# A table block loaded in 16 pieces beside its building, and dense products spread over the slots

## The chip, the cores and the metric

One core of a Trainium2 chip runs the whole program. The metric is the device time of one execution in microseconds, the median of several runs. Engines: TensorE (matmuls; PE in the profile, PEld its weight loads), VectorE (DVE), ScalarE (ACT), GpSimd (POOL) and SyncE (SP), which here does nothing but issue DMAs in order.

## What is computed

A chain of four graph layers over 6250 nodes with 128 features and 100000 edges. Only the first touches the change. It applies a linear map and then, three times, sums the rows of each node's sources (self loops excluded) and mixes:

```python
h = x @ W_pre + b_pre
loop_mask = (src != dst).astype(h.dtype)[:, None]
for l in range(L):                     # L = 3
    msgs = h[src] * loop_mask
    agg = jax.ops.segment_sum(msgs, dst, num_segments=N)
    x_neigh = agg @ W_conv[l] + b_conv[l]
    h = jnp.concatenate([x_neigh, h], axis=-1) @ W_upd[l] + b_upd[l]
    h = jax.nn.relu(h)
```

The other three layers come after it, from about 2000 us on, and are the same in both kernels.

## The kernel before

The sum over edges is done as a dense product with a count table A (for each destination row and each source, how many edges), built once and used in three passes (and once more in the last layer). Nodes are 49 blocks of 128 (BLOCKS). The table has 791 strips (STRIPS) of 8 destination rows; one strip is 128 x 392 fp16 numbers, 98 KB, 784 bytes in each of 128 partitions. Sixteen strips (SPB) make a block of the table; there are 50 of these (VB).

**Building.** A loop of 1184 slots (BSLOTS). In slot s VectorE makes two one-hots of 392 columns (line 1041; every fourth slot also line 1037), TensorE clears one column and adds two matmuls into one of four PSUM banks (lines 1753, 1757), ScalarE copies a bank into one of eight strip buffers (BODY = 8, line 1423, semaphore evacuated), and SyncE writes the buffer to the table A_d in DRAM (line 544, semaphores strip_out, one for each buffer). ScalarE waits for the write of eight slots before, TensorE for the evacuation, VectorE may be four slots ahead (HOTS). The rows come from a plan in SBUF, read into registers every eighth slot (line 454). Strip k is final in DRAM by slot k + 392 at the latest.

**First dense pass, beside the building.** All engines walk the same step counter s to LAST_STEP; what belongs to a block u of the table is placed at fixed offsets from FIRST_AT + 16 u. SyncE issues the load of block u in one piece, 1568 KB (line 534), at step 415 + 16 u, behind real_row (line 533, 32 KB, one row broadcast to all partitions); both count on a_in of the buffer u % 3 (ABLK). Line 530 waits for the products of block u - 3, which used the buffer. VectorE takes the self loops out of the block (unloop, line 962, two instructions, at FIRST_AT - 8 and - 6, after a wait for a_in). TensorE multiplies the block with the 49 source blocks (block_products, line 1722, 49 products of 384 columns): 12 or 13 products after each fourth slot. The sums, their split into three bf16 parts, new_product (lines 1732 and 1735) and next_product (line 1744) follow at later offsets.

**Passes two and three** have no building beside them: load_block, unloop_both and block_products in one go for each block.

The order on every engine is written out by hand; instructions of one engine run in that order. The lines that matter: constants 75 to 81; strips_in and load_at 398 to 404; load_block and SyncE's loop 522 to 549; unloop 955 to 962; block_products 1713 to 1724; TensorE's loop 1746 to 1772.

Of the kernel before, what the change touches and what calls it, by code (L numbers as in the profile page):

```python
# [28 lines left out]
P = 128  # L29
BLOCKS = -(-N // P)  # L30
# [21 lines left out]
LAYERS = 3  # L52
# [4 lines left out]
ES_TILES = -(-E // ES)  # L57
CHUNK = 2048
CUTS = -(-E // CHUNK) - 1
STRIP = 8  # L60
KEYS = BLOCKS * STRIP
STRIPS = (NP_ + CUTS) // STRIP + 1
VB = -(-STRIPS * STRIP // P)
SPB = P // STRIP
VB_COLS = [min(SPB, STRIPS - u * SPB) * STRIP for u in range(VB)]
BODY = 8
BSLOTS = -(-(ES_TILES + STRIPS + 1) // BODY) * BODY
# [7 lines left out]
HOTS = 4  # L75
ABUF = 4
ABLK = 3
FIRST_AT = 440
LAST_STEP = FIRST_AT + SPB * (VB + 2) - SPB + 26
AT_UNLOOP, AT_HOT = (-8, -6), -4  # L80
AT_S0, AT_S1, AT_S2, AT_TOP, AT_REST, AT_MID, AT_LOW = 20, 21, 22, 24, 29, 30, 35
# [57 lines left out]
def gnn(nc, io, out):  # L139
# [5 lines left out]
    with ctx:  # L145
        def sb(name, shape, dt=fp32):
            return ctx.enter_context(nc.sbuf_tensor(name, shape, dt))

        def sem(name):
            return ctx.enter_context(nc.semaphore(name))  # L150

        def dram(name, shape, dt=fp32):
            return nc.dram_tensor(name, shape, dt)


        A_d = dram("A_d", [P, A_ROWS, KEYS], fp16)
# [3 lines left out]
        real_d = dram("real_d", [VB, P], bf16)  # L160
# [20 lines left out]
        real_row = sb("real_row", [P, ABUF, P], bf16)  # L181
# [58 lines left out]
        strip_out = [sem(f"strip_out{b}") for b in range(BODY)]  # L240
        q_top, q_mid, q_low = sem("q_top"), sem("q_mid"), sem("q_low")
        a_in = [sem(f"a_in{b}") for b in range(ABUF)]
        agg_done, agg_summed, agg_top, agg_rest, agg_mid, agg_low = (sem(f"agg_{n}") for n in ("done", "summed", "top", "rest", "mid", "low"))
# [3 lines left out]
        ld_x2 = sem("ld_x2")  # L247
# [61 lines left out]
        rows_view = lambda p, w=D: pl[:, p, :].rearrange("p (b d) -> p b d", d=w)  # L309
# [72 lines left out]
        a_blk = [all_planes[:, b * (NP_ // 2):(b + 1) * (NP_ // 2)].bitcast(fp16).rearrange("p (v k) -> p v k", k=BLOCKS) for b in range(ABLK)]  # L382
# [12 lines left out]
        real_hot3 = rg[:, 768:768 + 4 * P].bitcast(bf16).rearrange("p (b n) -> p b n", b=4)  # L395
        agg_left3 = rg[:, 1280:1280 + 2 * P].rearrange("p (b n) -> p b n", b=2)

        def strips_in(u):

            return min((u + 1) * SPB + ES_TILES, BSLOTS - 1)  # L400

        def load_at(u):

            return strips_in(u) + BODY

        def dense_at(step, offset):

            d = step - FIRST_AT - offset
            return d // SPB if d >= 0 and d % SPB == 0 else None
# [42 lines left out]
        def steps_at(engine, at, n, top):  # L452

            return nc.values_load_multi_w_load_instructions(
                steps[0:1, at:at + n], engines=[engine], min_val=0, max_val=top,
                skip_runtime_bounds_check_because="the set-up takes banks modulo their number, and rows from the strips and the dummies")[1]
# [14 lines left out]
        def _(sp):  # L471
# [47 lines left out]
            sp.dma_start(real_d[:, :], realT).then_inc(st_plan, 16)  # L519


            def load_block(n):

                u = n % VB
                k = VB_COLS[u] // STRIP
                if n < VB:
                    for t in range(strips_in(u) - BODY + 1, strips_in(u) + 1):
                        sp.wait_ge(strip_out[t % BODY], 16 * (t // BODY + 2))
                if n >= ABLK:
                    sp.wait_ge(agg_done, n - ABLK + 1)  # L530
                if n == 2 * VB + ABUF:
                    sp.dma_start(rows_view(5), io["x"].rearrange("(b p) d -> p b d", p=P)).then_inc(ld_x2, 16)
                sp.dma_start(real_row[:, n % ABLK, :], real_d[u:u + 1, :].broadcast_to([P, P])).then_inc(a_in[n % ABLK], 16)
                sp.dma_start(a_blk[n % ABLK][:, 0:VB_COLS[u]].rearrange("p (g r) k -> p g (r k)", r=STRIP), A_d[:, u * SPB:u * SPB + k, :]).then_inc(a_in[n % ABLK], 16)

            sp.wait_ge(ld_row, 48)
            sp.wait_ge(st_plan, 64)
            loaded = 0
            for s in range(BSLOTS):
                b = s % BODY  # L540
                if b == 0:
                    rows = steps_at(mybir.EngineType.SP, 4 * s + 3 * BODY, BODY, A_ROWS - 1)
                sp.wait_ge(evacuated, BANKS + s + 1)
                sp.dma_start(A_d[:, bass.ds(rows[b], 1), :], strips[:, b:b + 1, :]).then_inc(strip_out[b], 16)
                if loaded < VB and s == load_at(loaded):
                    load_block(loaded)
                    loaded += 1
            for n in range(loaded, LAYERS * VB):
                load_block(n)

            sp.wait_ge(slot_out, SJ)
# [27 lines left out]
            for q in range(PAIRS):  # L579
# [7 lines left out]
                for u in (2 * q, 2 * q + 1):  # L587
                    k = VB_COLS[u] // STRIP
# [93 lines left out]
        def _(dve):  # L682
# [272 lines left out]
            def unloop(n, j):  # L955

                u, b = n % VB, n % ABLK
                w = VB_COLS[u]
                dve.wait_ge(a_in[b], 32 * (n // ABLK + 1))
                if 0 <= u - 1 + j < BLOCKS:  # L960
                    at = a_blk[b][:, 0:w, u - 1 + j]
                    return dve.scalar_tensor_tensor(at, real_row[:, b, 0:w], slot_id[:, j:j + 1], at, ALU.not_equal, ALU.mult)
# [68 lines left out]
            for s in range(LAST_STEP):  # L1031
# [11 lines left out]
                for j in range(2):  # L1043
                    u = dense_at(s + SPB, AT_UNLOOP[j] + SPB)
# [4 lines left out]
                u = dense_at(s + SPB, AT_HOT + SPB)  # L1049
                if u is not None and u < VB:  # L1050
                    hot(u)
                for offset, stage in ((AT_S0, sum_0), (AT_S1, sum_1), (AT_S2, sum_2), (AT_REST, rest_of), (AT_LOW, low_of)):
                    u = dense_at(s, offset)
                    if u is not None and u < VB:
                        stage(u)
                u = dense_at(s, NEXT_REST + SPB * NEW_LAG)
                if u is not None and u < BLOCKS:
                    next_rest_of(0, u)
                u = dense_at(s, NEXT_LOW + SPB * NEW_LAG)
# [14 lines left out]
            for l in range(1, LAYERS):  # L1074
                for u in range(VB + 2):
                    n = l * VB + u
# [87 lines left out]
            for c in range(CHUNKS + LAG_O):  # L1164
# [5 lines left out]
                k = c - LAG_O  # L1170
# [23 lines left out]
            for c in range(CHUNKS + 1):  # L1194
                if c < CHUNKS:
                    u = UNIT["hb", c]
# [58 lines left out]
            for c in range(CHUNKS + 3):  # L1255
# [4 lines left out]
                if c >= 3:  # L1260

                    k = slice((c - 3) * CB, (c - 2) * CB)
# [30 lines left out]
            for q in range(PAIRS + 1):  # L1293
                for k in range(TWOS if q < PAIRS else AT_SPLIT[1] + 1):
                    if q < PAIRS:
                        t = q * TWOS + k
# [7 lines left out]
                        n = IN_TWO[k]  # L1304
# [5 lines left out]
            for c in range(CHUNKS + 1):  # L1310
# [5 lines left out]
                if c >= 1:  # L1316
                    k = c - 1
# [4 lines left out]
                    n = min(CH, N - k * CH) // 2  # L1322
# [268 lines left out]
        def _(pe):  # L1591
# [3 lines left out]
            u = UNIT["off", 0]  # L1595
# [4 lines left out]
            u = UNIT["slot", 0]  # L1600
# [66 lines left out]
            u = UNIT["when", 0]  # L1667
# [15 lines left out]
            u = UNIT["t_real", 0]  # L1683
# [3 lines left out]
            for k in range(5):  # L1687
                u = UNIT["t_keys", k]
# [8 lines left out]
            u = UNIT["fold", 0]  # L1697
# [15 lines left out]
            def block_products(n, first, end):  # L1713

                u = n % VB
                w = VB_COLS[u]
                if first == 0:
                    pe.wait_ge(unlooped, n + 1)
                    if n >= 2:
                        pe.wait_ge(agg_summed, n - 1)  # L1720
                for k in range(first, end):
                    last = pe.matmul(ps_agg(u), a_blk[n % ABLK][:, 0:w, k], q_rows[n // VB % 2][:, k].rearrange("p t n -> p (t n)"),  # L1722
                                     start=(k == 0), stop=(k == BLOCKS - 1))
                if end == BLOCKS:
                    last.then_inc(agg_done, 1)
# [20 lines left out]
            for s in range(LAST_STEP):  # L1746
                if s < BSLOTS:
                    b = s % (BODY // 2)
                    if b == 0:
                        banks = steps_at(mybir.EngineType.PE, s // BODY * 4 * BODY + s % BODY * 2, BODY, (BANKS - 1) * 512)  # L1750

                    pe.wait_ge(evacuated, s + BANKS - 1)
                    pe.matmul(flat[:, bass.ds(banks[2 * b], 1)], no_weights, key_row[:, 0:1], start=True, stop=True, skip_group_check=True)
                    pe.wait_ge(src_ready, s // HOTS + 1)
                    pe.wait_ge(hots_ready, s + 1)
                    for k in range(2):
                        last = pe.matmul(flat[:, bass.ds(banks[2 * b + 1], KEYS)], src_hot[:, s // HOTS % 2, :, k * HOTS + s % HOTS], key_hot[:, s % HOTS, k, :],  # L1757
                                         start=False, stop=True, skip_group_check=True)
                    last.then_inc(counted, 1)
                if s == FIRST_AT:  # L1760
                    pe.wait_ge(q_low, CHUNKS)
                u, i = divmod(s - FIRST_AT, SPB)
                if 0 <= u < VB:
                    if i % HOTS == HOTS - 1:
                        block_products(u, BLOCKS * (i + 1 - HOTS) // SPB, BLOCKS * (i + 1) // SPB)
                b = dense_at(s, NEW_PE + SPB * NEW_LAG)
                if b is not None and b < BLOCKS:
                    new_product(0, b)
                b = dense_at(s, NEXT_PE + SPB * NEW_LAG)
                if b is not None and b < BLOCKS:  # L1770
                    next_product(0, b)
# [57 lines left out]
            with pe.Fori(0, LOOPS) as i:  # L1829
                for q in range(QPL):  # L1830
                    pe.wait_ge(gathered[q], i * (16 * GROUP) + 16 * GROUP * (L1 * LOOPS + 1))
                    pe.wait_ge(sel_ready, selected(L1, i * QPL + q))
                    for g in range(GROUP):
                        s = q * GROUP + g
# [13 lines left out]
            for c in range(CHUNKS):  # L1848
                u = UNIT["meanT", c]
# [5 lines left out]
            for c in range(CHUNKS + LAG_O):  # L1855
                if c < CHUNKS:
                    await_out(pe, "meanT", c)
                    for m in range(MIX):

                        u = UNIT["mix", MIX * c + m]  # L1860
# [4 lines left out]
                if c >= LAG_O:  # L1865

                    k = c - LAG_O
# [105 lines left out]
            for q in range(PAIRS + 1):  # L1973
                for k in range(TWOS if q < PAIRS else AT_FOLD[1] + 1):
                    if q < PAIRS:
                        t = q * TWOS + k
# [15 lines left out]
                    if q and k in AT_FOLD:  # L1992
                        b = 2 * q - 3 + AT_FOLD.index(k)
# [81 lines left out]
```

## Time and profile before

| | us |
|---|---|
| median of three runs (5197.88 to 5209.58) | 5204.49 |
| the profiled execution | 5206.31 |
| its span, first to last instruction | 5204.5 |
| TensorE busy, mean granted clock | 4751.5, 0.978 |
| VectorE busy | 3645.6 |
| ScalarE busy | 2726.3 |

The span is divided by work: set-up to 110 us, building alone to about 383 us, building with the first pass to 1200 us, the rest of the first pass to 1241 us, passes two and three to about 2100 us, and the other layers. Times in the rows are from the span's start. A group of matmuls overlaps, so its duration is longer than the distance from its start to the next group's; the distance is what the engine is occupied. "x" is a count. In a wait row "A <- B" the engine of A stood until B had finished.

### The profile page before, as it was taken

What the parts mean: (1) busy time and instruction counts of PE and PEld (TensorE: products, weight loads), DVE (VectorE), ACT (ScalarE), POOL (GpSimd) and SP (SyncE); (2) the same over time, 40 slices, a digit from 0 to 9 for tenths busy, and PEclk for the clock granted to TensorE, in tenths of its full rate; (3) what the DMA queues carried; (4) which work ended last, traced back from release to release, by engine and by line L of the source; (5) the groups of instructions that cost most, each with busy time, mean ns of one, the idle gap of its engine ahead of it and who ended that gap; (6) DMA issues with size and microseconds to landing.
All of it is one profiled execution on the core that took longest, in us unless ns stands there. A gap on an engine that the chain in (4) does not pass through costs nothing.

```text
span 5204.5 us, 104696 instructions
## 1 busy us (share of the span) xinstructions
PE 4751.5 (91%) x27719; PEld 3482.3 (67%) x27720; DVE 3645.6 (70%) x9506; ACT 2726.3 (52%) x7037; POOL 1834.9 (35%) x1948
## 2 busy tenths in 40 slices
PE   4888999999999999899999998799999999999998
PEld 3446777778888888644444444577777776777775
DVE  7997777774444333488888888766666666788886
ACT  4664444442111011488888888543333333788884
POOL 1000000000110000177777776577777775111111
PEclk9999999999999999899999999799999999999999
DMA  3446556565555555322222222244434444133330
GB/s 90 156 157 195 193 188 193 186 194 187 194 203 186 190 191 190 101 56 55 56 55 55 55 55 52 73 111 107 107 107 107 107 107 110 77 129 144 133 119 25
DMA packets 389108, 650.09 MB, mean 125 GB/s; under 512 B 91667, under 2 KB 330221, under 8 KB 363706
## 3 DMA queue, kind: packets, MB, share of 16 engines
q1 hardware_dynamic: 331370, 526.22, 30.6%
q0 software_dynamic: 57424, 120.01, 9.7%
q8 instruction: 157, 2.57, 0.2%
q14 instruction: 157, 1.29, 0.1%
HBM read 511.57 MB, written 134.42 MB: 124 GB/s over the span
## 4 chain that ended last, share of the span: by engine, by line
PE 48%; POOL 23%; issue 10%; DMA 9%; DVE 6%; ACT 2%; SPq 2%; DVEq 0%; ACTq 0%; POOLq 0%
PE ps L1722 19%; POOL rg L608 14%; PE ps L1981 8%; DMA A_d<-scaled 6%; PE ps L1757 6%; POOL planes L654 4%; POOL rg L654 4%; PE ps L1898 2%; PE ps L1644 2%; DMA rg<-tab_L,tabs 1%; DMA planes<-tab_L,tabs 1%; PE ps L1907 1%; PE ps L1900 1%; DVE rg L1041 1%; PE ps L1914 1%
## 5 line engine op out<-in xcount | busy, mean ns | idle before, releaser
L1722 PE MATMUL ps<-planes 128*128 128x384 bf16 (+1 forms) x7350 | 1254.1, 328 | 2.8 <-issue 1.4
L1722 PEld LDWEIGHTS ps<-planes 128*128 128x128 f16 (+1 forms) x7350 | 1038.7, 143 | 162.7 <-issue 12.5
L608 POOL DMA_INDIRECT rg<-tab_L,tabs x832 | 799.1, 961 | 842.2 <-DMA tab_L<-planes 589.0
L1479 ACT ACTIVATE scaled<-onehot,rg 128x128 f32<-128x128 f32 x2912 | 873.9, 387 | 179.5 <-DMA rg<-tab_L,tabs 166.8
L1843 PE MATMUL ps<-scaled,rg 128*128 128x512 f32 x1664 | 906.8, 635 | 0.0
L1423 ACT ACTIVATE scaled<-ps 128x392 f16 x1184 | 539.7, 496 | 516.2 <-PE ps L1757 377.1
L1041 DVE TENSOR_SCALAR rg<-onehot,tabs 128x392 f16<-128x392 f16 x2368 | 623.4, 322 | 199.2 <-PE ps L1757 189.0
L1842 PEld LDWEIGHTS ps<-rg,onehot 128*128 128x128 f32 x1664 | 283.6, 188 | 594.7 <-DVE planes L1141 466.2
L1981 PE MATMUL ps<-tabs,planes 128*128 128x256 f32 x2450 | 588.1, 392 | 12.6 <-DVE tabs L1305 10.4
L1757 PE MATMUL ps<-rg 128*128 128x392 f16 x2368 | 563.7, 353 | 20.7 <-DVE rg L1041 3.9
L1141 DVE TENSOR_TENSOR planes<-planes,ps 128x512 f32 x832 | 571.5, 687 | 3.5 <-issue 0.3
L1562 ACT ACTIVATE scaled<-ps,att 128x256 f32<-128x256 f32 x1225 | 503.5, 497 | 113.8 <-DVE tabs L1305 105.8
L1305 DVE TENSOR_TENSOR tabs<-scaled,planes 128x512 f32<-128x512 f32 x625 | 488.4, 804 | 82.9 <-PE ps L1981 38.6
L1981 PEld LDWEIGHTS ps<-tabs,planes 128*128 128x128 f32 x2450 | 449.7, 189 | 118.2 <-DVE tabs L1305 33.2
L838 DVE TENSOR_TENSOR planes<-planes,ps 128x128 f32 x832 | 239.4, 288 | 319.1 <-PE ps L1914 234.7
L654 POOL DMA_INDIRECT rg<-tab_L,tabs x416 | 398.0, 957 | 167.2 <-issue 122.2
L654 POOL DMA_INDIRECT planes<-tab_L,tabs x416 | 393.8, 947 | 126.8 <-issue 121.9
L630 POOL DMA_INDIRECT scaled<-in_edges,tsi x7 | 7.6, 1092 | 1172.4 <-DMA A_d<-scaled 1137.7
L1521 ACT ACTIVATE planes<-ps,cols 128x512 f32<-128x512 f32 x208 | 143.0, 687 | 446.2 <-PE ps L1900 434.9
L1389 ACT ACTIVATE planes<-agg_room 128x128 bf16<-128x128 f32 (+1 forms) x150 | 46.1, 307 | 622.2 <-DVE agg_room L998 622.2
L984 DVE COPY agg_room<-ps 128x128 f32<-128x128 f32 (+1 forms) x150 | 43.4, 289 | 451.8 <-PE ps L1722 451.8
L1842 PE MATMUL ps<-rg,onehot 128*128 128x5 f32 x1664 | 254.9, 224 | 109.6 <-DVE planes L1141 63.7
(273 smaller groups left out, 6990.0 us busy)
## 6 DMA issues: line engine op xcount, KB each, us to landing
planes<-A_d SPq DMA_DIRECT2D x196, 1568.0 KB, 8.4
A_d<-scaled SPq DMA_DIRECT2D x1184, 98.0 KB, 1.9
planes<-rows_d SPq DMA_DIRECT2D x209, 256.0 KB
rg<-tab_L,tabs POOLq DMA_INDIRECT x1248
planes<-tab_L,tabs POOLq DMA_INDIRECT x416
real_row<-real_d SPq DMA_DIRECT2D x200, 32.0 KB, 4.4
planes<-w_d SPq DMA_DIRECT2D x209, 9.0 KB
tab_L<-planes SPq DMA_DIRECT2D x7, 476.0 KB, 3.1
```

Of the source, the lines that this page charges most:

```text
L608: pool.indirect_dma_start(ring[:, q * GROUP + g, 0:width], None, table[:, :], bass.IndirectOffsetOnAxis(idxT[:, at:at + 1], 0)).then_inc(g ...
L654: pool.indirect_dma_start(max_rows[q * GROUP + g], None, tab2[:, :], bass.IndirectOffsetOnAxis(idxT[:, at:at + 1], 0)).then_inc(max_rows_i ...
L1041: last = dve.tensor_scalar(key_hot[:, s % HOTS, h, :], key_row, keyT[:, h, s:s + 1], None, ALU.is_equal)
L1141: dve.tensor_tensor(at, at, ps[:, 2 * (s % 4), :].rearrange("p (m n) -> p m n", n=P), ALU.add).then_inc(acc_done, 1)
L1423: act.activation(strips[:, b, :], flat[:, bass.ds(banks[b], KEYS)], ACT.Copy).then_inc(evacuated, 1)
L1479: last = act.activation(scaled[:, s % 4, m * P:(m + 1) * P], onehot[:, q % 2, g, :], ACT.Copy, scale=ring[:, s, D + m:D + m + 1])
L1562: last = act.activation(gate[:, t % 4, :, :, j], ps_adv(q).rearrange("p (i n) -> p i n", i=2), ACT.Sigmoid, bias=att[:, 2 * k + j, 0:1])
L1722: last = pe.matmul(ps_agg(u), a_blk[n % ABLK][:, 0:w, k], q_rows[n // VB % 2][:, k].rearrange("p t n -> p (t n)"), start=(k == 0), stop=(k ...
L1757: last = pe.matmul(flat[:, bass.ds(banks[2 * b + 1], KEYS)], src_hot[:, s // HOTS % 2, :, k * HOTS + s % HOTS], key_hot[:, s % HOTS, k, :] ...
L1842: pe.matmul(ps[:, 2 * (s % 4) + 1, 0:MIX + 1], onehot[:, q % 2, g, :], ring[:, s, D:D + MIX + 1], start=True, stop=True)
L1843: pe.matmul(ps[:, 2 * (s % 4), :], ring[:, s, 0:D], scaled[:, s % 4, :], start=True, stop=True).then_inc(mm_done, 1)
L1981: last = pe.matmul(ps_pair(q), rows_view(3)[:, 2 * k + j, :], weight[t % 3][:, :, :, j].rearrange("p i n -> p (i n)"), start=(k == 0 and j ...
```

## The change

A block load of the first pass is replaced by sixteen loads of one strip each. Load k is issued at step k + 400, right behind the strip write of that step; the first strip of a block brings real_row with it. Each waits for the write of the slot eight before. Seven of the strips are loaded behind the loop. The counts for which VectorE waits follow (block_in). TensorE issues 3 or 4 products after every slot in place of 12 or 13 after every fourth. FIRST_AT goes from 440 to 428, and with it all offsets of the dense work. Passes two and three load blocks as before.

```diff
-FIRST_AT = 440
+FIRST_AT = 428
...
-        def strips_in(u):
-
-            return min((u + 1) * SPB + ES_TILES, BSLOTS - 1)
-
-        def load_at(u):
-
-            return strips_in(u) + BODY
+        def strip_in(k):
+
+            return min(k + 1 + ES_TILES, BSLOTS - 1)
+
+        def block_in(n):
+
+            return sum(16 * (1 + (VB_COLS[m] // STRIP if m < VB else 1)) for m in range(n % ABLK, n + 1, ABLK))
...
+            def load_strip(k):
+
+                u, i = divmod(k, SPB)
+                if i == 0:
+                    load_row(u)
+                for t in range(strip_in(k) - BODY + 1 if k == 0 else strip_in(k), strip_in(k) + 1):
+                    sp.wait_ge(strip_out[t % BODY], 16 * (t // BODY + 2))
+                sp.dma_start(a_blk[u % ABLK][:, i * STRIP:(i + 1) * STRIP].rearrange("p (o r) k -> p o (r k)", o=1), A_d[:, k:k + 1, :]).then_inc(a_in[u % ABLK], 16)
...
-                if loaded < VB and s == load_at(loaded):
-                    load_block(loaded)
-                    loaded += 1
-            for n in range(loaded, LAYERS * VB):
+                if 0 <= s - strip_in(0) - BODY < STRIPS:
+                    load_strip(s - strip_in(0) - BODY)
+            for k in range(BSLOTS - strip_in(0) - BODY, STRIPS):
+                load_strip(k)
+            for n in range(VB, LAYERS * VB):
                 load_block(n)
...
-                dve.wait_ge(a_in[b], 32 * (n // ABLK + 1))
+                dve.wait_ge(a_in[b], block_in(n))
...
-                    if i % HOTS == HOTS - 1:
-                        block_products(u, BLOCKS * (i + 1 - HOTS) // SPB, BLOCKS * (i + 1) // SPB)
+                    block_products(u, BLOCKS * i // SPB, BLOCKS * (i + 1) // SPB)
```

load_row holds what load_block did ahead of the table's own DMA: the wait for the buffer (agg_done) and the load of real_row.

## Rows read from the trace of the kernel before

**Rows 1.** The page, part 1: busy time, share of the span, instructions.

```profile
PE 4751.5 (91%) x27719; PEld 3482.3 (67%) x27720; DVE 3645.6 (70%) x9506; ACT 2726.3 (52%) x7037; POOL 1834.9 (35%) x1948
```

**Rows 2.** Busy table by stretch: PE, PEld, DVE, ACT, POOL, clock, DMA share, GB/s.

```profile
110.40:372.70 262.30, 219.93 (x1199) 121.49 (x1199) 258.40 (x908) 179.57 (x400) 0.00 (x0) 0.99 0.48 153
...
410.80:1200.80 790.00, 741.45 (x4933) 586.49 (x4934) 603.06 (x2115) 378.49 (x964) 0.00 (x0) 0.99 0.60 191
...
450.60:1134.00 683.40, 640.06 (x4279) 507.81 (x4278) 522.77 (x1838) 327.21 (x837) 0.00 (x0) 0.99 0.60 192
```

**Rows 3.** The same, of line 1423 alone: ACT busy (count), clock, DMA share, GB/s.

```profile
110.40:372.70 262.30, 179.57 (x400) 0.99 0.48 153
372.70:410.80 38.10, 18.18 (x40) 0.83 0.62 200
410.80:1200.80 790.00, 341.92 (x744) 0.99 0.60 191
```

**Rows 4.** Waits, 450.6 to 1134 us: total, times, longest.

```profile
ACT scaled L1423 <- DMA A_d<-scaled: 105.6, 38, 4.6
...
PE ps L1753 <- ACT scaled L1423: 38.8, 44, 2.4
```

**Rows 5.** The chain of work by line, 400 to 1260 us.

```profile
by line: DMA A_d<-scaled 37.4%; PE ps L1722 23.5%; PE ps L1757 16.2%; ACT scaled L1423 4.8%; issue 4.4%; SPq L454 2.3%; SPq L544 1.8%; SPq L534 1.8%; SPq L533 1.8%; PE ps L1735 1.6%; PE ps L1753 1.3%; PE ps L1732 1.1%; PE ps L1744 0.4%; SPq
```

**Rows 6.** Timeline of TensorE: start, duration, line, operation, count.

```profile
813.40 0.17 PE L1753 MATMUL ps<-onehot 128*128 128x1 f16 x1
...
813.79 0.17 PE L1753 MATMUL ps<-onehot 128*128 128x1 f16 x1
...
815.31 2.28 PE L1722 MATMUL ps<-planes 128*128 128x384 bf16 x13
817.42 0.17 PE L1753 MATMUL ps<-onehot 128*128 128x1 f16 x1
...
822.83 0.39 PE L1732 MATMUL ps<-planes,matA 128*128 128x128 f32 x2
823.05 0.50 PE L1735 MATMUL ps<-planes 128*128 128x128 bf16 x6
823.38 0.17 PE L1753 MATMUL ps<-onehot 128*128 128x1 f16 x1
```

**Rows 7.** Timeline of SyncE's queue, at 300 us and at 825 us.

```profile
300.76 1.91 SPq L544 DMA_DIRECT2D A_d<-scaled  x4
...
825.37 0.33 SPq L533 DMA_DIRECT2D real_row<-real_d  x1
825.75 0.42 SPq L534 DMA_DIRECT2D planes<-A_d  x1
```

**Rows 8.** DMA issues, us to landing: 200 to 370, 450 to 1134, whole span.

```profile
A_d<-scaled SPq DMA_DIRECT2D x259, 98.0 KB, 1.7
...
A_d<-scaled SPq DMA_DIRECT2D x642, 98.0 KB, 3.8
planes<-A_d SPq DMA_DIRECT2D x40, 1568.0 KB, 8.5
real_row<-real_d SPq DMA_DIRECT2D x40, 32.0 KB, 4.5
...
cst<-in_cst SPq DMA_DIRECT2D x1, 128.0 KB, 2.5
```

**Rows 9.** Waits of SyncE's queue, 200 to 370 us and 450 to 1134 us.

```profile
SPq L544 <- ACT scaled L1423: 7.0, 16, 0.6
...
SPq L544 <- ACT scaled L1423: 200.2, 165, 3.8
```

**Rows 10.** Lines 454 and 544 on SyncE: duration in ns min/median/max.

```profile
L454 SPq TENSOR_LOAD <-planes x148: 520/531/962, 93.0 to 1192.0; - x148
...
L544 SPq DMA_DIRECT2D A_d<-scaled x1184: 332/333/1885, 111.1 to 1201.0; - x198
```

**Rows 11.** Timeline of VectorE at the subtraction of the self loops.

```profile
823.11 0.82 DVE L962 SCALAR_TENSOR_TENSOR planes<-real_row,slot_id,planes 128x128 f16<-128x128 bf16 x1
...
823.96 1.01 DVE L1041 TENSOR_SCALAR rg<-onehot,tabs 128x392 f16<-128x392 f16 x4
```

More of the change, by code:

```diff
@@ L519, in _, with load_row @@
             sp.dma_start(real_d[:, :], realT).then_inc(st_plan, 16)
[L522 to L528, printed above, removed]
+            def load_row(n):
                 if n >= ABLK:
@@ L532, in load_block @@
                     sp.dma_start(rows_view(5), io["x"].rearrange("(b p) d -> p b d", p=P)).then_inc(ld_x2, 16)
+                u = n % VB
                 sp.dma_start(real_row[:, n % ABLK, :], real_d[u:u + 1, :].broadcast_to([P, P])).then_inc(a_in[n % ABLK], 16)
+            def load_strip(k):
[5 more added lines that the diff above has]
+                sp.dma_start(a_blk[u % ABLK][:, i * STRIP:(i + 1) * STRIP].rearrange("p (o r) k -> p o (r k)", o=1), A_d[:, k:k + 1, :]).then_inc(a_in[u % ABLK], 16)
+            def load_block(n):
+                u = n % VB
+                k = VB_COLS[u] // STRIP
+                load_row(n)
                 sp.dma_start(a_blk[n % ABLK][:, 0:VB_COLS[u]].rearrange("p (g r) k -> p g (r k)", r=STRIP), A_d[:, u * SPB:u * SPB + k, :]).then_inc(a_in[n % ABLK], 16)
@@ L537, in _ @@
             sp.wait_ge(st_plan, 64)
-            loaded = 0
             for s in range(BSLOTS):
```

## The prediction

> **What bounds the kernel now.** I read first the page's head: TensorE is busy 91% of 5204.5 us, so only stretches with gaps can give anything [rows 1]. Next the busy table by stretch [rows 2] and the same table for the evacuation of a slot alone (line 1423, one ACTIVATE per slot, so a clock of the slots) [rows 3]. Slots 0 to 399 take 262.3/400 = 0.656 us each; VectorE is busy 258.4 of 262.3 us there and sets the pace with its two one-hots. Slots 400 to 1183 take 38.1 + 790.0 = 828.1 us, and the 744 with dense products 1.062 us each. In these no engine is full: TensorE 741 of 790 us, VectorE 603, ScalarE 378.
>
> The waits say why [rows 4]: ScalarE waited 105.6 us for the landing of strip writes, in 38 waits (one in nearly every block), up to 4.6 us, and TensorE then waited for ScalarE, 38.8 us. The chain of waits goes through the same thing: the write A_d<-scaled is 37.4% of the chain of 400 to 1260 us, more than any other line [rows 5]. The cause: on SyncE's queue sixteen strip writes follow each 1568 KB block load, and the load takes 8.5 us to land where a lone write takes 1.7 [rows 8]. ScalarE has eight strip buffers, so it runs dry.
>
> The second loss is the burst. In TensorE's timeline [rows 6] slots start 0.39 us apart (813.40, 813.79), but the group of four from 813.40 to its products at 815.31 takes 1.91 us where 4 x 0.395 = 1.58 would do: its last slot waits for an evacuation.
>
> **What the change can free.** TensorE's work of one block of 16 slots, without any wait, from [rows 6]: 16 x 0.395 = 6.3 us of slots; 49 products at 2.11/13 = 0.1625 (815.31 to 817.42), 8.0; one new_product 0.55 (822.83 to 823.38); one next_product, of the form of that one's first product, 0.22 (822.83 to 823.05). Sum 15.05 us, 0.94 a slot, against the 1.062 measured. VectorE needs 522.8 us for the 642 slots of 450 to 1134 us, 0.81 a slot, and ScalarE 327.2, 0.51 [rows 2, 8]. Spread products let an evacuation run under them, so both losses above go. That is worth up to 0.12 us a slot.
>
> **What it adds: SyncE's queue.** One block load (issue 0.42 us) becomes 16 strip loads, each in the same in-order queue ahead of the next strip write. What such a DMA costs the queue: four writes with no wait between them take 1.91 us, so (1.91 - 0.33)/3 = 0.527 us a write, its register work and issue; real_row to block load is 0.38 (825.37 to 825.75), an issue with a fixed address and one wait carried by the instruction [rows 7]. The register load of every eighth slot adds 0.531/8 = 0.066 [rows 10]. So per slot: write 0.527 (it holds 0.01 of rounding; 0.52 elsewhere), register load 0.066, strip load 0.38, real_row 0.38/16 = 0.024. Sum 0.99 us. That is above TensorE's 0.94: **SyncE becomes the bound.** It did not bind before: of 450 to 1134 us it waited 200.2 us for evacuations [rows 9].
>
> 0.99 is a floor, since some issues take up to 1.9 us against 0.33 [rows 10]. Bounds for the mean: in 200 to 370 us SyncE waited only 7.0 us, so 259 writes cost (170 - 7.0)/259 = 0.629 each, register load within. Against 0.52 + 0.066 that is 0.043 of slow issues per write. From 450 to 1134 us it is (684 - 200.2)/642 = 0.754, of which the block load, real_row and their waits are about 0.7/16 = 0.045: 0.71 a write. The slow issues there come right after the block load, and that load goes. I take the first: 0.629 + 0.38 + 0.024 = 1.033, and 0.012 for slow issues of the strip load (it adds issues, but what stalls them comes by time, not by issue): **1.045 us a slot**. Upper bound 0.71 + 0.38 + 0.024 = 1.114, and 1.19 if the strip load is slowed as much as the write.
>
> **Sum.** Slots 400 to 1183: 784 x 1.045 = 819.3 us, less about 3.3 us, since at the end ScalarE is some three slots ahead of SyncE and the next stage waits for neither: 816.0 against 828.1, so -12.1. FIRST_AT 428 starts the products 12 steps earlier, so behind slot 1184 there are 12 x 49/16 = 37 products fewer, x 0.1625 = -6.0 (behind the last slot TensorE has products and no slots, so they lie on the path). Together -18.1: 5204.5 - 18.1 = 5186.4 us span. The profiled run took 5206.3 us and the median is 5204.5, so span and median stand alike, and I predict **5186 us**.
>
> **Small parts and waits.** The bytes stay. The engines' time of a 784-byte packet is known from the writes: 98 KB in 0.656 us makes a DMA share of 0.48, so 0.31 us of the 16 engines per strip [rows 3]; strip in and strip out make 0.63 of 1.045 us, no bound. Each strip load waits for a write of eight slots before, long landed (1.7 us). real_row's wait for the block three back comes at step 400 + 16u, and that block's last product stands at step 395 + 16u: ended. VectorE's subtraction of the loops (line 962) now sits at step 420 where the last strip load is issued at 415. VectorE has hots 420 built and stops in front of line 962 for the landing; behind it are the hots of slot 421, for which TensorE waits. A read of 128 KB lands in 2.5 us [rows 8]. In that time SyncE has slots 416 to 421 evacuated and in hand, 6 x 1.0 us, of which 6.0 - 2.4 = 3.6 us are left when the strip lands. VectorE needs 0.85 us for lines 962 and 1029 (823.11 to 823.96) and 0.5 for the hots [rows 11], TensorE and ScalarE 1.3 more: 2.7 us. So SyncE doesn't run dry and the wait costs nothing, by a margin of 1 us. Before 428 the stall at the first block (slots 416 on) is there in both. The passes after it keep their block loads: 0.
>
> **A rule against it.** Strips of 98 KB pass the engines at 0.31 us, as the writes show [rows 3]. The Trainium skill, DMA: Bandwidth & Descriptors, section Rules for kernel authors, asks to coalesce into transfers of a MiB or more; its table under Bandwidth gives 0.95 us for 64 KB, from which an estimate for 98 KB is 1.1 us, and two of those per slot would make 2.2 us and add some 900 us. The trace disagrees for the writes; for reads from this stride no row stands. The nearest slow read is real_row: 32 KB land in 4.5 us, 2 us more than the 128 KB read [rows 8]. The same page, section Issuing engines are not separate DMA queues, calls the sequencer's time to start a DMA usually small relative to the DMA; here 0.33 us of issue stand beside 0.31 us of transfer, and I expect the issue to set the pace.
>
> **Rivals.**
> A: slow issues vanish with the block load, SyncE at its floor: 784 x 0.99 = 776.2, -3.3 - 828.1 - 6.0 = -61: 5143 us. For it: the median issue is 0.333 [rows 10]. Against: plain slots have no load either and show 0.629.
> B: SyncE is no bound (shorter issue), TensorE at 0.94: 737 - 828 - 6 = -97: 5107 us.
> C, the other side: the write's slow issues stay as between block loads, 1.12 us a slot: 878.1 - 3.3 - 828.1 - 6.0 = +41: 5245 us. Break-even is where 784 x t - 3.3 = 834.1, t = 1.068, only 0.02 above my value. For it: twice as many issues, and 0.71 a write in the touched stretch. Just below break-even lies no change.
> D: the strip lands late. Past 3.6 us SyncE idles each block; at real_row's 4.5 us that is 0.9 x 48 = +43: 5229 us.
> E: reads of strips pass the engines as slowly as real_row: 2 us each, 784 x 2.3 = 1800 us: about 6170 us. It is the skill's coalescing rule as it would act here.
> F: the change doesn't do what it says, pieces landing together as one load did: no gain beyond the tail, 5198 us; within no change.
>
> **Chances.** Forecast (1.02 to 1.054 a slot, 5166 to 5194) 0.32; A 0.14; B 0.05; no change, the band 1.054 to 1.08 and F, 0.18; C 0.20; D 0.08; E 0.03. Faster by over 0.2% (what a measurement of this kernel can tell from no change) 0.51, same 0.18, slower 0.31. The range leaves out B, E, a part of A and the far end of C: 5135 to 5255. The gaining cases' own range is 5107 to 5194.
>
> **What would show it.** Right: SyncE's waits for evacuations near zero between 430 and 1190 us; strip write and strip load alternating at 1.0 to 1.07 us a pair; ScalarE waiting for A_d<-scaled in small waits of under 1 us all along; DMA share still near 0.6; VectorE waiting for the a_blk load once a block. Wrong: waits of ScalarE for TensorE dominate (B), pairs at 1.1 us or more (C), SyncE waiting after each block's last strip (D), DMA share near 1 (E).

## The result, and the profile after

The changed kernel takes 5297.42 us (median; 5291.57 to 5302.59) against 5203.01 us for the one before in the same comparison: ratio 1.0179, 95% interval 1.0168 to 1.0190. It is 94 us slower. The forecast was 18 us faster, with a range to 5255.

The busy table by stretch, of the kernel after (PE, PEld, DVE, ACT, POOL, granted clock, DMA share, GB/s). The first line answers to the first of [rows 2], the second is the building beside the first pass:

```profile
110.40:372.70 262.30, 219.39 (x1193) 121.23 (x1194) 257.67 (x902) 178.26 (x398) 0.00 (x0) 0.99 0.48 153
...
450.00:1134.00 684.00, 578.57 (x3824) 463.86 (x3825) 470.86 (x1653) 320.55 (x751) 0.00 (x0) 0.94 0.64 171
```

The building alone is unchanged. In the second stretch every engine is less busy than before, and the DMA engines carry 171 GB/s where they carried 192. The same table of the evacuation alone (one per slot), kernel after:

```profile
450.00:1134.00 684.00, 285.01 (x574) 0.94 0.64 171
```

684.0/574 = 1.19 us a slot, against 1.062 in [rows 3]. Over 784 slots that is 100 us, the whole loss. Passes two and three run as before: TensorE busy 879.5 of 888.2 us before and 877.2 of 886.0 us after, in two stretches that begin where pass two does (1241.6 and 1344 us).

Who waits for whom in the same stretch of the kernel after:

```profile
ACT scaled L1434 <- PE ps L1768: 336.8, 500, 5.3
DVE planes L973 <- DMA planes<-A_d: 185.1, 36, 8.1
...
PE ps L1768 <- DVE rg L1052: 106.7, 36, 5.9
ACT scaled L1434 <- DMA A_d<-scaled: 24.8, 35, 2.4
```

The wait that the change aimed at is gone: ScalarE for strip writes, 105.6 us in [rows 4], is 24.8. In its place stands a longer row: VectorE waits 185.1 us for strip loads, 5.1 us in each of 36 blocks, and TensorE, which needs the hots queued behind that wait, 106.7 us. Read alone, these rows say "the loads land late". SyncE's own queue tells why:

```profile
SPq L538 <- DMA A_d<-scaled: 24.5, 16, 2.3
SPq L554 <- ACT scaled L1434: 0.6, 2, 0.4
```

Where it waited 200.2 us for evacuations before [rows 9], it waits 0.6 us now. An engine that waits for nothing is the one that sets the pace. (The first row, 24.5 us, can't be a wait for the write that it names: ScalarE had waited for the same write before it filled the buffer that SyncE has just sent. The time is real; it is slow issues put down to the nearest semaphore.) SyncE's timeline, kernel after (line 554 strip write, 538 strip load, 529 real_row), answering to [rows 7]:

```profile
824.67 0.43 SPq L538 DMA_DIRECT2D planes<-A_d  x1
825.87 0.34 SPq L554 DMA_DIRECT2D A_d<-scaled  x1
826.27 0.43 SPq L538 DMA_DIRECT2D planes<-A_d  x1
826.88 0.34 SPq L554 DMA_DIRECT2D A_d<-scaled  x1
827.27 0.43 SPq L538 DMA_DIRECT2D planes<-A_d  x1
...
834.80 0.99 SPq L554 DMA_DIRECT2D A_d<-scaled  x1
835.84 0.43 SPq L529 DMA_DIRECT2D real_row<-real_d  x1
836.31 0.44 SPq L538 DMA_DIRECT2D planes<-A_d  x1
```

A pair of write and load takes 1.00 us (826.27 to 827.27) with no wait in it, and 1.60 where the register load falls (824.67 to 826.27); now and then an issue is slow (0.99 at 834.80). The strip load's issue is 0.43 us, not 0.33: it starts 0.06 us behind the end of the write's issue, while the write starts 0.18 us behind the end of the load's and takes 0.34. The landing is no problem (DMA issues by line, kernel after):

```profile
planes<-A_d SPq DMA_DIRECT2D x573, 98.0 KB, 2.7
A_d<-scaled SPq DMA_DIRECT2D x572, 98.0 KB, 2.4
```

### The profile page after: what moved, and what is told of

Same layout as the page of the kernel before. It is cut to its first block, busy times and chain, and to the rows that moved or that the text cites. A ratio compares the mean times of both kernels' runs of the same rounds, so it can differ in the third digit from the quotient of the medians.

```text
span 5303.3 us, 105241 instructions
## 1 busy us (share of the span) xinstructions
PE 4763.1 (90%) x27719; PEld 3498.3 (66%) x27720; DVE 3648.1 (69%) x9506; ACT 2762.4 (52%) x7037; POOL 1833.8 (35%) x1948
## 4 chain that ended last, share of the span: by engine, by line
PE 46%; POOL 23%; issue 10%; DVE 7%; DMA 6%; SPq 6%; ACT 2%; DVEq 0%; ACTq 0%; POOLq 0%
PE ps L1733 18%; POOL rg L619 14%; PE ps L1991 8%; PE ps L1768 5%; POOL planes L665 4%; POOL rg L665 4%; SPq L554 3%; SPq L538 2%; PE ps L1908 2%; DMA planes<-A_d 2%; DVE rg L1052 2%; PE ps L1655 2%; DMA rg<-tab_L,tabs 2%; PE ps L1917 1%; PE ps L1910 1%
## 5 line engine op out<-in xcount | busy, mean ns | idle before, releaser
L1733 PE MATMUL ps<-planes 128*128 128x384 bf16 (+1 forms) x7350 | 1369.4, 332 | 6.4 <-DVE planes L973 3.6
L1434 ACT ACTIVATE scaled<-ps 128x392 f16 x1184 | 568.8, 497 | 583.1 <-PE ps L1768 534.0
L1768 PE MATMUL ps<-rg 128*128 128x392 f16 x2368 | 626.0, 359 | 160.9 <-DVE rg L1052 149.8
L1768 PEld LDWEIGHTS ps<-rg 128*128 128x128 f16 x2368 | 246.9, 156 | 249.7 <-issue 173.6
L973 DVE SCALAR_TENSOR_TENSOR planes<-real_row,slot_id,planes 128x128 f16<-128x128 bf16 (+1 forms) x294 | 218.6, 874 | 270.6 <-DMA planes<-A_d 270.6
```

Source lines behind the costliest of these rows:

```text
L1434: act.activation(strips[:, b, :], flat[:, bass.ds(banks[b], KEYS)], ACT.Copy).then_inc(evacuated, 1)
```

## The experiments

The versions were measured in three groups, each with the kernel before beside it; its medians were 5191.6, 5203.1 and 5188.7 us. These differ by 0.28%, so across groups a difference below some 0.3% can't be told from nothing, neither by the ratios nor by the microseconds. The number of evacuations between 450 and 1100 us, one a slot, gives the pace of the stretch beside it.

### Undo the spreading of the products

```diff
-                    block_products(u, BLOCKS * i // SPB, BLOCKS * (i + 1) // SPB)
+                    if i % HOTS == HOTS - 1:
+                        block_products(u, BLOCKS * (i + 1 - HOTS) // SPB, BLOCKS * (i + 1) // SPB)
```

> The changed kernel with one part undone: 12 or 13 products after every fourth slot again, strip loads and FIRST_AT 428 kept. Theory S (SyncE's queue is the bound: 1.20 us of issues for each slot, two DMAs): TensorE's order doesn't matter, 5297 us within 15, and SyncE waits for evacuations under 5 us in all between 450 and 1134 us. Theory T (spread products cost TensorE time through switches of weights and bank): back by most of the loss, 5200 to 5230 us.

Measured 5295.33 us, ratio 1.0206 (1.0189 to 1.0223): 2 us under the changed kernel by the medians, 0.27% over it by the ratios, so no difference that can be told. The pace is the same, 544 evacuations in 650 us against 545 (x is the count; the changed kernel's row stands further down):

```profile
450.00:1100.00 650.00, 255.25 (x544) 0.95 0.64 172
```

SyncE doesn't wait for evacuations at all between 450 and 1134 us (its one row is the slow issues, 20.5 us). TensorE's order doesn't matter in this kernel. Theory T falls.

### The spreading alone, on the kernel before

The reverse of the diff above, in the kernel before; block loads and FIRST_AT 440 stay.

> The kernel before with one part added: 3 or 4 products after every slot; block loads and FIRST_AT 440 kept. Theory S: the waits for an evacuation inside a group of four go (about 0.8 us a block, 47 blocks, -37 us), the wait behind the block load stays: 5165 us, between 5140 and 5195. Theory T: slower than before, 5240 us or more.

Measured 5197.28 us, ratio 1.0011 (1.0001 to 1.0021): no gain, a miss for theory S. The waits inside the groups went (slots start 0.88 us apart in its trace, at 808.70, 809.58 and 810.46), but the wait behind the block load grew to fill the room. The row of this kernel, 450 to 1100 us:

```profile
ACT scaled L1423 <- DMA A_d<-scaled: 125.8, 42, 4.7
```

That is 125.8 us in 650, against 105.6 in 683 before [rows 4]. I read it so, without a run of its own: with the block load in SyncE's queue the chain through the DMA (write behind load, 37.4% of the chain in [rows 5]) sets the block's time, and TensorE's groups only fill it.

### Four strips and two strips a load

The edit of the version with four; the one with two has 2 in place of 4. block_in counts the new number of loads.

```diff
                 u, i = divmod(k, SPB)
-                if i == 0:
+                if i % 4 != 4 - 1 and k != STRIPS - 1:
+                    return
+                i0 = i // 4 * 4
+                k0 = k - i + i0
+                if i0 == 0:
                     load_row(u)
...
-                sp.dma_start(a_blk[u % ABLK][:, i * STRIP:(i + 1) * STRIP].rearrange("p (o r) k -> p o (r k)", o=1), A_d[:, k:k + 1, :]).then_inc(a_in[u % ABLK], 16)
+                sp.dma_start(a_blk[u % ABLK][:, i0 * STRIP:(i + 1) * STRIP].rearrange("p (g r) k -> p g (r k)", r=STRIP), A_d[:, k0:k + 1, :]).then_inc(a_in[u % ABLK], 16)
```

> The changed kernel with four strips in each load: 4 loads of 392 KB a block in place of 16 of 98 KB, issued behind their last strip. Spread products and FIRST_AT 428 kept. Theory S: SyncE needs 0.63 + 4 x 0.475/16 + 0.03 = 0.78 us a slot, no bound; TensorE's 0.94 is next, 5110 to 5150 us, faster than both kernels. Theory D (small reads and writes mixed are slow in the DMA engines): a gain of half the way at most, since writes stay at 784 bytes, 5200 to 5250 us. Theory T: 5240 us or more.

> The changed kernel with two strips in each load, 8 loads a block. Theory S: SyncE needs 0.63 + 8 x 0.475/16 + 0.03 = 0.90 us a slot and slow issues on top, beside TensorE's 0.94: 5120 to 5160 us, between the version with four and halfway to the changed kernel. Theory D: in proportion to small packets, 5210 us or more.

Four: 5130.62 us, ratio 0.9889 (0.9872 to 0.9905). Two: 5133.95 us, ratio 0.9871 (0.9854 to 0.9887). Both clearly faster than the kernel before, and alike. Halving the number of issues gave back everything that the change had lost and more; halving it again gave nothing. So the bound has passed to something else below two loads. The waits of the version with four (450 to 1100 us):

```profile
DVE planes L977 <- DMA planes<-A_d: 108.2, 42, 3.4
...
PE ps L1772 <- DVE rg L1056: 17.1, 26, 1.2
```

This is rival D of the prediction, small: VectorE meets the last load 2.6 us before it lands, and TensorE loses 17.1 us of 650. SyncE in the version with two waits 17.3 us for evacuations, in the one with four 117.0: the first stands at the edge of its bound, the second doesn't.

### The same loads from another engine's queue

GpSimd is idle in this stretch. In this version it issues the 791 strip loads and 50 real_row loads, in the same pieces, with the same waits; VectorE waits on a count of their own (a_sw).

```diff
-                if 0 <= s - strip_in(0) - BODY < STRIPS:
-                    load_strip(s - strip_in(0) - BODY)
-            for k in range(BSLOTS - strip_in(0) - BODY, STRIPS):
-                load_strip(k)
...
+            pool.wait_ge(st_plan, 64)
+            for k in range(STRIPS):
+                load_strip_p(k)
...
+                if n < VB:
+                    dve.wait_ge(a_sw[b], block_in(n))
```

> The changed kernel with the same 791 strip loads and their 50 real_row loads issued by GpSimd, whose queue is empty in this stretch, in place of SyncE (semaphores of their own for the count). Bytes, pieces and landing stay. Theory S: SyncE falls to about 0.63 us a slot and waits for evacuations again; GpSimd's issue of 128 rows takes 0.54 to 1.0 us, so 5110 to 5190 us. Theory D (engines or landing are the bound, not the issue): 5280 us or more.

Measured 5097.08 us, ratio 0.9825 (0.9809 to 0.9841): 94 us faster than the kernel before, 1.75%, and more than expected (5110 at best). The busy table of this version:

```profile
450.00:1100.00 650.00, 650.00 (x4618) 547.82 (x4617) 583.32 (x1986) 387.27 (x907) 400.74 (x734) 1.00 0.81 218
```

TensorE is busy 650.00 of 650 us, at full clock, and the evacuations number 691: 0.941 us a slot. That is the 0.94 which the prediction added up for TensorE from [rows 6]. SyncE waits 238.0 us for evacuations again. Pieces and bytes are those of the changed kernel, but more than the issuing engine differs: GpSimd doesn't walk the steps and issues a load 3 or 4 slots earlier in the order of the writes, and its queue moves a strip in larger packets than the 784 bytes of the other queues. The DMA table of this version (packets, MB, share of the engines, 450 to 1100 us) has 34584 packets for 70.88 MB:

```profile
q0 software_dynamic: 34584, 70.88, 46.9%
```

So theory D needs the next version too.

The second version of this kind lets ScalarE issue each strip load, right behind the evacuation of its step.

```diff
                     act.activation(strips[:, b, :], flat[:, bass.ds(banks[b], KEYS)], ACT.Copy).then_inc(evacuated, 1)
+                    if 0 <= s - strip_in(0) - BODY < STRIPS:
+                        load_strip_a(s - strip_in(0) - BODY)
```

> The changed kernel with the strip loads issued by ScalarE right after its evacuation of the same step, in place of SyncE. Bytes, count and waits stay. Theory S (an issue costs the time of the engine that issues it): ScalarE has 0.51 us of work a slot, 0.09 of register loads and gets 0.35 to 0.45 of issue, 0.95 to 1.05 a slot, just at or above TensorE's 0.94: 5100 to 5190 us. Theory D (number of small DMAs, whoever issues): 5280 us or more.

Measured 5098.37 us, ratio 0.9825 (0.9808 to 0.9841), as good as GpSimd. Here the loads come at the steps of the changed kernel, and in its packets of 784 bytes (450 to 1134 us, 707 strip loads):

```profile
q10 hardware_dynamic: 108430, 72.63, 43.6%
```

Only the issuing engine differs, and theory D falls. The time is 2 us under the expected range, which had booked each issue as time of ScalarE's own. The timeline shows why a busy engine could take the issues:

```profile
801.44 0.50 ACT L1447 ACTIVATE scaled<-ps 128x392 f16 x1 [0.62 <-PE ps L1786]
801.46 0.33 ACTq L1403 DMA_DIRECT2D planes<-A_d  x1
```

The issue (801.46) runs on ScalarE's queue while its ACTIVATE (801.44 to 801.94) executes, so it is hidden under the work it stands behind, and it takes 0.33 us.

### Same issues, an eighth of the bytes

```diff
+                if u < ABLK:
+                    ...
+                else:
+                    sp.dma_start(a_blk[u % ABLK][:, i * STRIP:i * STRIP + 1].rearrange("p (o r) k -> p o (r k)", o=1), A_d[:, k:k + 1, 0:BLOCKS]).then_inc(a_in[u % ABLK], 16)
```

> The changed kernel, but from the fourth block of the table on each strip load moves only the first of its 8 rows, 98 bytes in a partition in place of 784: same 791 issues, same waits, an eighth of the bytes (7 of 8 rows of these blocks are left out, so the products use old rows). Theory S (issue time of SyncE): 5297 us within 15, strip load issues still 0.43 us. Theory D (bytes or engines): the engines carry half, back to 5150 to 5220 us.

Measured 5296.24 us, ratio 1.0178 (1.0161 to 1.0195): the changed kernel's ratio is 1.0179. The busy table of the evacuations shows it at one look, first this version, then the changed kernel:

```profile
450.00:1100.00 650.00, 271.85 (x548) 0.94 0.40 99
```

```profile
450.00:1100.00 650.00, 270.85 (x545) 0.94 0.65 171
```

DMA share 0.40 in place of 0.65, 99 GB/s in place of 171, and the same number of slots (548 and 545). The loads' bytes cost nothing here.

### FIRST_AT back at 440

```diff
-FIRST_AT = 428
+FIRST_AT = 440
```

> The changed kernel with FIRST_AT back at 440: 12 more slots between a block's last strip load and the subtraction of its loops. Theory S: the wait for the last strip is only SyncE's lag in another place, and it moves to ScalarE's wait for strip buffers; the pace stays 1.20 us a slot and 12 steps of products come back: 5297 + 6 = 5303 us, within 12. Theory L (VectorE's early wait for the landing at step 420 makes the loss): most of it comes back, 5200 to 5230 us.

Measured 5329.70 us, ratio 1.0239 (1.0222 to 1.0256). Theory L falls, but so does the number of S: +0.6%, about 31 us over the changed kernel, where 6 were expected. SyncE's waits in this version, 450 to 1134 us:

```profile
SPq L529 <- PE ps L1733: 30.9, 33, 3.1
```

real_row waits for the last product of the block three back. With 428 that product is five steps past when SyncE comes to it. With 440 it stands at step 407 + 16u and SyncE comes at 400 + 16u, so it waits 0.9 us in nearly every block, and on an engine that is the bound each wait is paid in full. The shift to 428 was needed for the early real_row, not for the products. As expected, VectorE's wait for the landing moved over to ScalarE: it waits 395.4 us for A_d<-scaled (450 to 1300 us).

### What spreading and the 12 steps are worth without SyncE at its bound

The version on GpSimd's queue, once with the bursts, once with FIRST_AT 440.

> The version with strip loads on GpSimd's queue, products in bursts after every fourth slot again. It prices the spreading once the loads are out of the way. Theory S with the burst's wait for evacuations: 0.06 to 0.08 us a slot more than 0.942, 784 slots, 5097 + 50 = 5145 us, between 5125 and 5165. Rival: the spreading gives nothing, as it did alone on the kernel before, 5097 us within 10.

Measured 5137.00 us, ratio 0.9873 (0.9857 to 0.9890), against 0.9825 with spread products: 25 us by the ratios, 40 us by the medians. By the count of evacuations it is 653 against 691 in 650 us, 0.995 against 0.941 us a slot, which is 42 us over 784 slots. Spreading pays, by a little less than the 0.06 to 0.08 us a slot that were expected.

> The version with strip loads on GpSimd's queue, FIRST_AT 440 in place of 428. It prices the 12 steps without SyncE at its bound. By the sum of the prediction: 37 products less in the tail against 12 slots that now carry products: between +3 and +10 us over 5097, 5100 to 5107 us. Rival: as large as on the changed kernel (+32 us), where SyncE's wait for the buffer came back: 5125 us or more.

Measured 5099.35 us, ratio 0.9830 (0.9814 to 0.9846): the 12 steps can't be told from nothing (0.05%, intervals overlap). The expected 3 to 10 us lie within the interval too.

### Whole block loads from GpSimd's queue

The kernel before in all but the queue: 1568 KB loads, bursts, FIRST_AT 440.

> The kernel before (block loads of 1568 KB, bursts, FIRST_AT 440) with the first pass's block loads issued by GpSimd in place of SyncE. Theory Q (strip writes stand behind the load because both are in one queue of each DMA engine; two queues take turns): the write's landing falls from 8 us to 2 to 4 us beside a load, ScalarE's wait for strip buffers goes, 5150 to 5175 us. Theory B (the load's bytes hold the engines whoever issues it): as before, 5200 us within 12. Then the pieces are needed, not only another queue.

Measured 5146.44 us, ratio 0.9922 (0.9905 to 0.9938): faster, and 4 us under the range of theory Q. Theory B falls by its time. The load takes as long to land as ever, and the median landing of a write falls from 3.8 us [rows 8] to 3.2 (DMA issues by line, 450 to 1134 us, then a row of the waits in the same stretch):

```profile
A_d<-scaled SPq DMA_DIRECT2D x688, 98.0 KB, 3.2
planes<-A_d POOLq DMA_DIRECT2D x43, 1568.0 KB, 8.6
```

```profile
ACT scaled L1461 <- DMA A_d<-scaled: 38.9, 29, 2.6
```

But the writes beside a load still wait for it, as theory Q says they would not. The longest landings are as long as before (the write's line alone, 450 to 1134 us; the kernel before, then this version):

```profile
DMA to landing us min/median/max: 1.6/3.8/9.7
```

```profile
DMA to landing us min/median/max: 1.6/3.2/9.8
```

Counted behind each load, the first write lands in 3.1 us here (median; 7.8 in the kernel before), the second in 8.2 (7.8 before). One strip slips past; the others wait, whichever queue the load came by. Two more things differ from the kernel before: GpSimd issues the load as soon as the last of its writes has landed, five to seven slots earlier in the order of the writes, and SyncE has no load to issue between its writes. ScalarE's wait of [rows 4] falls from 105.6 to 38.9 us all the same, with no piece cut. Which of the three brings it down is not shown.

The version with pieces and the same bursts (0.9873) runs at the same pace in the stretch (evacuations, whole loads first, then pieces):

```profile
450.00:1100.00 650.00, 300.43 (x655) 1.00 0.69 206
```

```profile
450.00:1100.00 650.00, 300.03 (x653) 1.00 0.78 206
```

So with the loads on GpSimd's queue the pieces added nothing to the pace. The ratios differ by 0.5%, the medians by 9 us (0.2%), from different groups and with FIRST_AT 428 against 440.

## Why the prediction was wrong

The bound was named rightly: the strip loads put SyncE at its bound, above TensorE's 0.94 us, and the waits of ScalarE behind the block load went. What was wrong is the price of a slot on SyncE, 1.045 us by the prediction and 1.19 measured; the break-even, 1.068, lay between. The sign of being right, a write and a load alternating at 1.0 to 1.07 us, came true (1.00) while the time did not: such a pair leaves out the register load, real_row and the slow issues.

- **The strip load's queue time, the step that failed.** It was taken as 0.38 us, from real_row's distance to the block load. That is the price of an issue that follows a pause. Right behind another issue it is 0.47 (835.84 to 836.31, issue 0.43 of it; a pair's 1.00 less the write's 0.527 gives the same), and every strip load stands right behind a write. The same rows 7 held the hint: the block load, issued right behind real_row, took 0.42, and the prediction names it without asking why. Together with 0.60 in place of 0.531 for the register load and 0.47 for real_row the floor is (7 x 1.00 + 1.60)/8 + 0.47/16 = 1.104 us, not 0.99. That is 0.114 x 784 = 89 us, most of the error's 117 us (span 5303.3 against 5186.4).
- **Slow issues.** Taken as 0.043 + 0.012 = 0.055 a slot; measured 1.19 - 1.104 = 0.086. The rest of the error, 0.03 x 784 = 24 us. Whether they come by time or by issue stays open: by time it is 0.043/0.629 = 0.068 us in each us in the building alone and 0.086/1.19 = 0.072 here; by issue 0.043 for one write and 0.043 for each of the two. But either way the 0.012 for the strip load was too small: by time a slot of 1.045 us would hold 0.071, not 0.055.
- **Rival C** was the right one in kind, SyncE too slow, at 5245 us, but not in its cause: it kept the writes' slow issues, and what cost more was the load's own issue. The upper bound of 1.19, worked out for both DMAs slowed, equals the measured 1.19 by luck: it was made of a floor of 0.99 and 0.20 of slow issues, where 1.104 and 0.086 were measured. Still it stood in the text, and the range did not reach it. A bound that comes from the trace belongs in the range.
- **TensorE's 0.94** was right where nothing else binds (0.941 on GpSimd's queue). Rival B, which rests on it, was 97 us under the kernel before; the two other queues measured 94 and 90 us under it.
- **The landing and D.** With 98 KB pieces on SyncE it was no bound: SyncE waited 0.6 us in all for evacuations, so VectorE's stall did not reach it. With four strips a load it was a small one, 17.1 us of TensorE's time.
- **Rival E and the coalescing rule.** The Trainium skill, DMA: Bandwidth & Descriptors, section Rules for kernel authors, would have large transfers. Here small transfers lost, but not in the DMA engines, since an eighth of the bytes took the same time. In the changed kernel the engines were busy 0.64 of 1.19 us, 0.76 us a slot for write and load together, where the estimate of 1.1 us for each, from the table of that page, would ask for 2.2. With another engine issuing, the 98 KB pieces (0.9825) beat the loads of four on SyncE's queue (0.9889), and with bursts they kept the pace of whole block loads (653 and 655 slots in 650 us). What has to be kept low is the number of issues on a full queue.
- **The issuing engine.** The Trainium skill, DMA: Bandwidth & Descriptors, section Issuing engines are not separate DMA queues, says that spreading DMAs over engines saves only the time to start them, usually small. In this kernel that time was everything: 1.0179 to 0.9825 with ScalarE in place of SyncE, same packets and same steps. For these DMAs it isn't small: 0.33 to 0.43 us of issue beside 0.76/2 = 0.38 us of the engines' time.
- **The tail** was booked at -6 us for 12 steps. Without SyncE at its bound they gave nothing that can be told (0.05%, with 6 us inside the interval); with it, the shift avoided a wait worth 31 us that the prediction had passed over, since it costed only the shifted version.
- **Spreading** alone gave nothing, and the prediction did not price it alone: it counted both losses as removed together. The burst's loss was hidden behind the load's: taking the load off SyncE's queue alone gave 0.8% (1.3% with the pieces and FIRST_AT 428), taking the bursts away alone nothing, all together 1.75%.

What stays open: where the slow issues come from (0.33 or 0.43 us as a rule, up to 2.2 us at times). With an eighth of the bytes they stayed, so the strips' bytes are not it. No version here takes another suspect away. Open too is what in the version with whole block loads on GpSimd's queue cut ScalarE's wait, since most writes beside a load still waited for it.

## What to carry to other kernels

Before cutting one DMA into many, add up the queue that issues them: write, load, register loads and all, at the price of an issue that follows another issue, and against the slot time of the engine that is to become the bound. If the sum is above it, cut into fewer pieces or issue from an engine that is idle, or whose issue hides under its own instruction; here that turned 1.8% slower into 1.8% faster. Try the whole load on another queue before cutting it: here it kept the pace of the pieces. Read the longest landings beside the median, which can fall while the ones that hold up an engine stay. When two losses lie in one loop, removing one may give nothing until the other is gone, so price each alone.

## What was not expected of the hardware

- An issue on SyncE costs 0.33 us after a pause and 0.43 us right behind another one, with the same 128 rows (real_row: 0.33 in [rows 7], 0.43 at 835.84 above). A short pause does: the writes that start 0.18 us behind the end of a load's issue take 0.34.
- A DMA issued by ScalarE right behind an ACTIVATE of 0.50 us runs beside it: the 689 evacuations between 450 and 1100 us each had such an issue behind them, and TensorE was busy 649.8 of the 650 us.
- A load of 1568 KB holds up writes of 98 KB from another queue as well: behind it the first write landed in 3.1 us, the second in 8.2, the slowest of all in 9.8 (7.8, 7.8 and 9.7 with both in SyncE's queue).
- The granted clock fell with the stalls: 0.94 in the stretch of the changed kernel, where TensorE stands up to 5.9 us in each block, 1.00 on GpSimd's queue, where it never stands.
